# Copies moved from ScalarE to VectorE, up products four experts ahead, and the norm constant inside the aggregation

## The diff under test

It has three parts. In the second cross attention VectorE copies three of four turned blocks, and ScalarE one; the fourth copy stands behind the next group's minima, and the copy of the values stands ahead of the group's third copy. In the last feed-forward four up products go ahead of the first down product, with four banks and four Silu buffers, and the choice of the top two comes behind the first hidden product. In the norms the statistics tile has three more columns (0, 0, D*EPS), set once at the start; the aggregation reads them as a further group, so that its variance holds EPS, and the step that added EPS is gone.

```diff
+F1_AHEAD = 4
@@ x1_rounds
         steps += [("x1_exp", h + n) for n in range(G4)]
+        if g > 0:
+            steps.append(("x1_copy", h - 1))
         steps.append(("x1_block", h))
...
         steps += [("x1_copy", h), ("x1_copy", h + 1)]
-        if g == G4 - 1:
-            steps += [("x1_taken", g - 2), ("x1_taken", g - 1), ("x1_copy", h + 2)]
-        else:
-            steps.append(("x1_copy", h + 2))
-            if g == 0:
-                steps.append(("x1_keyed", 3))
-            if g == 2:
-                steps.append(("x1_taken", 0))
-        steps.append(("x1_copy", h + 3))
         if g == 1:
             steps.append(("x1_valued",))
-    return steps + [("x1_block", H - 1), ("x1_back", 0), ("x1_output", G4 - 1), ("x1_taken", G4 - 1)]
+        if g == G4 - 1:
+            steps += [("x1_taken", g - 2), ("x1_taken", g - 1)]
+        steps.append(("x1_copy", h + 2))
+        if g == 0:
+            steps.append(("x1_keyed", 3))
+        if g == 2:
+            steps.append(("x1_taken", 0))
+    return steps + [("x1_block", H - 1), ("x1_copy", H - 1), ("x1_back", 0), ("x1_output", G4 - 1),
+                    ("x1_taken", G4 - 1)]
@@ order
-    for e in range(2):
+    for e in range(F1_AHEAD):
         yield ("f1_up", e)
         yield ("f1_silu", e)
+    yield ("f1_hidden", 0)
     yield ("f1_choose",)
-    yield ("f1_hidden", 0)
+    yield ("f1_hidden", 1)
     yield ("f1_gates",)
-    yield ("f1_hidden", 1)
-    for e in range(2, E + 3):
-        if e <= E:
-            yield ("f1_up", e)
-            yield ("f1_silu", e)
-        yield ("f1_down", e - 2)
-        if e <= E:
-            yield ("f1_hidden", e)
-        yield ("f1_weigh", e - 2)
+    yield ("f1_hidden", 2)
+    for e in range(E + 1):
+        yield ("f1_down", e)
+        if e + F1_AHEAD <= E:
+            yield ("f1_up", e + F1_AHEAD)
+            yield ("f1_silu", e + F1_AHEAD)
+        if e + HIDS <= E:
+            yield ("f1_hidden", e + HIDS)
+        yield ("f1_weigh", e)
@@ f1_up
-                i = banks.take(pe, ("f1_h", e), SCORES)
+                i = banks.take(pe, ("f1_h", e), F1_UPS)        # F1_UPS = (0, 1, 2, 7)
@@ GpSimd, var
-                pool.tensor_tensor(rstd[:, q:q + 1], ve[:, q:q + 1], neghalf[:, :], ALU.pow).then_inc(rstd_new, 1)
+                pool.tensor_tensor(rstd[:, q:q + 1], mv[:, q, 1:2], neghalf[:, :], ALU.pow).then_inc(rstd_new, 1)
@@ VectorE, a0_project
+                mark(dve.memset(st[:, :, 6:8], 0.0))
+                mark(dve.memset(st[:, :, 8:9], D * EPS))
@@ VectorE, var (var_both alike, for two tiles)
-                link(dve.bn_stats(st[:, q, :], src))
-                link(dve.bn_aggr(mv[:, q, :], st[:, q, :]))
-                dve.tensor_scalar(ve[:, q:q + 1], mv[:, q, 1:2], EPS, None, ALU.add).then_inc(var_new, 1)
+                link(dve.bn_stats(st[:, q, 0:6], src))
+                dve.bn_aggr(mv[:, q, :], st[:, q, :]).then_inc(var_new, 1)
@@ VectorE, var_both
                 if kind == "d1_in":
+                    dve.wait_ge(var_new, VARS[(kind,)])
@@ copied_by_vector
-    return s % G4 < 2 or s == H - 1
+    return s % G4 != 2
```

More of the change, by code:

```diff
@@ L315 @@
 YS = (5, 3, 4)
+F1_UPS = (0, 1, 2, 7)
 D1_TURN, D1_O = (6,), (5,)
@@ L398, in decoder @@
         hid = sb("hid", [P, HIDS, 512])
-        sg = sb("sg", [P, 2, 256])
+        sg = sb("sg", [P, F1_AHEAD, 256])
         acc = sb("acc", [P, QT, D])
@@ L440, in decoder @@
         y = sb("y", [P, QT, D])
-        st = sb("st", [P, QT, 6])
+        st = sb("st", [P, QT, 9])
         mv = sb("mv", [P, QT, 2])
-        ve = sb("ve", [P, QT])
         rstd = sb("rstd", [P, QT])
@@ L1036, in f1_silu @@
                 i = banks.await_full(act, ("f1_h", e))
-                if e >= 2:
-                    banks.await_read(act, ("f1_h", e - 2))
-                act.activation(sg[:, e % 2, :], PS[:, i, 0:HH * P], ACT.Silu).then_inc(sg_new, 1)
+                if e >= F1_AHEAD:
+                    banks.await_read(act, ("f1_h", e - F1_AHEAD))
+                act.activation(sg[:, e % F1_AHEAD, :], PS[:, i, 0:HH * P], ACT.Silu).then_inc(sg_new, 1)
             part = {"a0_project": a0_project, "exps": exps, "table": table, "turn": turn, "values": values, "x0_exp": x0_exp,
@@ L1114, in var @@
                 pool.wait_ge(var_new, VARS[(kind, q)])
-                pool.tensor_tensor(rstd[:, q:q + 1], ve[:, q:q + 1], neghalf[:, :], ALU.pow).then_inc(rstd_new, 1)
+                pool.tensor_tensor(rstd[:, q:q + 1], mv[:, q, 1:2], neghalf[:, :], ALU.pow).then_inc(rstd_new, 1)
             def var_both(kind):
                 pool.wait_ge(var_new, VARS[(kind,)])
-                pool.tensor_tensor(rstd[:, :], ve[:, :], neghalf[:, :].to_broadcast([P, QT]), ALU.pow).then_inc(rstd_new, 1)
+                pool.tensor_tensor(rstd[:, :], mv[:, :, 1], neghalf[:, :].to_broadcast([P, QT]), ALU.pow).then_inc(rstd_new, 1)
             def normed(kind, q):
@@ L1309, in var_both @@
                     src = [PS[:, banks.await_full(dve, ("y", kind[:2], q)), 0:D] for q in range(QT)]
-                mark(dve.bn_stats(st[:, 0, :], src[0]))
-                link(dve.bn_stats(st[:, 1, :], src[1]))
+                mark(dve.bn_stats(st[:, 0, 0:6], src[0]))
+                link(dve.bn_stats(st[:, 1, 0:6], src[1]))
                 mark(dve.bn_aggr(mv[:, 0, :], st[:, 0, :]))
-                link(dve.bn_aggr(mv[:, 1, :], st[:, 1, :]))
-                dve.tensor_scalar(ve[:, :], mv[:, :, 1], EPS, None, ALU.add).then_inc(var_new, 1)
+                dve.bn_aggr(mv[:, 1, :], st[:, 1, :]).then_inc(var_new, 1)
                 if kind == "d1_in":
+                    dve.wait_ge(var_new, VARS[(kind,)])
                     for q in range(QT):
@@ L1495, in f1_hidden @@
                     banks.await_full(dve, ("f1_y", e - HIDS))
-                dve.tensor_tensor(hid[:, e % HIDS, 0:HH * P], PS[:, i, HH * P:2 * HH * P], sg[:, e % 2, :],
+                dve.tensor_tensor(hid[:, e % HIDS, 0:HH * P], PS[:, i, HH * P:2 * HH * P], sg[:, e % F1_AHEAD, :],
                                   ALU.mult).then_inc(banks.free[i], 1)
```

## What the kernel has to compute

```python
def _layernorm(x, axis=-1, eps=1e-05):
    m = jnp.mean(x, axis=axis, keepdims=True)
    v = jnp.var(x, axis=axis, keepdims=True)
    return (x - m) / jnp.sqrt(v + eps)

# second layer's cross attention, 16 heads of 8
scores = jnp.einsum('bhnd,bhkd->bhnk', q, k) / jnp.sqrt(jnp.float32(d))
first = jnp.tanh(gate) * jnp.ones_like(scores[..., :1])
rest = jax.nn.softmax(scores[..., 1:], axis=-1)
out = jnp.einsum('bhnk,bhkd->bhnd', jnp.concatenate([first, rest], axis=-1), v)
...
# second layer's feed-forward: 8 experts (top 2) and a shared one
h = jax.nn.silu(jnp.einsum('th,eih->tei', xt, wg)) * jnp.einsum('th,eih->tei', xt, wu)
y = jnp.einsum('tei,ehi->teh', h, wd)
return jnp.einsum('te,teh->th', w, y) + shared
```

## Baseline

| | before |
|---|---|
| time, median of 3 runs | 194.68 us (193.98 to 195.59) |
| profiled execution: its time / span on its slowest core | 194.24 us / 192.3 us |
| spans of the 8 cores | 189.9 to 192.3 us |
| granted TensorE clock, mean per core | 0.985 to 1.000 |
| busy: TensorE, its weight loads | 88%, 65% |
| busy: VectorE, ScalarE, GpSimd | 61%, 44%, 23% |
| chain that ended last, by engine | TensorE 49%, issue 15%, VectorE 14%, ScalarE 8%, GpSimd 7% |

### Profiler output for the unedited kernel

One profiled execution on the slowest core, in us unless ns is written; L12 is line 12 of the kernel. 1 busy time (PEld: TensorE's weight loads), 2 busy tenths in 40 slices (PEclk: granted clock), 3 DMA queues, 4 the chain that ended last, 5 costly groups with the idle time before them and its releaser, 6 DMA issues.

```text
span 192.1 us, 4417 instructions; the slowest of 8 cores (189.9 to 192.3 us)
## 1 busy us (share of the span) xinstructions
PE 169.4 (88%) x1656; PEld 125.7 (65%) x1656; DVE 116.7 (61%) x377; ACT 85.1 (44%) x209; POOL 45.0 (23%) x66
## 2 busy tenths in 40 slices
PE   7879989977799989898998999999798988888991
PEld 7658867856479987897755434242596455577991
DVE  0288998880876468555398667660434776544653
ACT  2146778873135941140401645568201677515220
POOL 8177294100300101288490000000013000020001
PEclk9999999999999999999999699999999999999999
DMA  4800746008940000000000000000000000000000
GB/s 143 262 7 3 257 183 231 0 3 276 297 181 5 0 0 0 3 3 0 2 3 0 0 5 0 0 0 5 0 0 3 0 0 3 0 3 0 2 0 14
DMA packets 1284, 9.11 MB, mean 47 GB/s; under 512 B 240, under 2 KB 496, under 8 KB 752
## 3 DMA queue, kind: packets, MB, share of 16 engines
q1 hardware_dynamic: 1264, 8.84, 13.6%
HBM read 8.77 MB, written 0.07 MB: 46 GB/s over the span
## 4 chain that ended last, share of the span: by engine, by line
PE 49%; issue 15%; DVE 14%; ACT 8%; POOL 7%; DMA 5%; SPq 0%; POOLq 0%; DVEq 0%; ACTq 0%
PE PS L539 38%; DMA of_third<-in_third 5%; PE PS L591 3%; PE PS L841 3%; POOL QB L1104 2%; ACT PR L931 2%; POOL QB L1109 2%; DVE PR L1219 2%; DVE QB L1356 1%; DVE least L1233 1%; DVE acc L1407 1%; PE PS L753 1%; PE PS L775 1%; PE PS L552 1%; ACT PT L917 1%
## 5 line engine op out<-in xcount | busy, mean ns | idle before, releaser
L539 PE MATMUL PS<-of_second 128*128 128x128 f32 x202 | 26.9, 279 | 2.2 <-DVEq L1275 1.1
L539 PEld LDWEIGHTS PS<-of_second 128*128 128x128 f32 x202 | 24.3, 192 | 6.0 <-issue 2.4
L1254 DVE TENSOR_REDUCE d_top<-PS 128x2 f32<-128x512 f32 x32 | 20.3, 687 | 6.8 <-PE PS L539 6.5
L1115 POOL TENSOR_TENSOR rstd<-ve,neghalf 128x1 f32<-128x1 f32 x9 | 5.0, 555 | 78.7 <-DVE ve L1298 78.7
L539 PE MATMUL PS<-QB,d_qs 32*128 32x512 f32 x64 | 20.8, 671 | 0.0
L539 PE MATMUL PS<-QB,d_k 32*128 32x512 f32 x64 | 20.3, 676 | 0.3 <-DVE d_top L1254 0.3
L931 ACT ACTIVATE PR<-PR,least 128x256 f32<-128x256 f32 x32 | 16.0, 500 | 8.9 <-DVE least L1219 8.8
L539 PE MATMUL PS<-k_all,QB 128*128 128x256 f32 x64 | 16.4, 387 | 2.1 <-POOL QB L1095 1.3
L979 ACT ACTIVATE PR<-PS 128x512 f32<-128x512 f32 x16 | 9.1, 597 | 16.1 <-PE PS L539 15.9
L917 ACT COPY PT<-PS 128x512 f32<-128x512 f32 (+1 forms) x23 | 12.5, 542 | 4.5 <-PE PS L841 3.5
L539 PEld LDWEIGHTS PS<-k_all,QB 128*128 128x128 f32 x64 | 11.1, 190 | 4.3 <-POOL QB L1095 1.7
(11 more groups left out here) (210 smaller groups left out, 317.7 us busy)
## 6 DMA issues: line engine op xcount, KB each, us to landing
of_sixth<-in_sixth SPq DMA_DIRECT2D x1, 3456.0 KB, 14.6
of_fourth<-in_fourth SPq DMA_DIRECT2D x1, 2056.0 KB, 10.0
of_fifth<-in_fifth SPq DMA_DIRECT2D x1, 1057.0 KB, 6.3
of_third<-in_third SPq DMA_DIRECT2D x1, 1025.0 KB, 9.1
of_first<-in_first SPq DMA_DIRECT2D x1, 586.0 KB, 4.5
of_second<-in_second SPq DMA_DIRECT2D x1, 320.0 KB, 7.0
d_w<-in_fifth SPq DMA_DIRECT2D x16, 4.0 KB
out<-X SPq DMA_DIRECT2D x1, 64.0 KB, 1.6
```

Of the source, the lines that this page charges most:

```text
L539: return pe.matmul(o, l, r, start=start, stop=stop, skip_group_check=True)
L1115: pool.tensor_tensor(rstd[:, q:q + 1], ve[:, q:q + 1], neghalf[:, :], ALU.pow).then_inc(rstd_new, 1)
L1254: dve.tensor_reduce(d1_top[:, g % 2, qt, :, at:at + 1].rearrange("p j w -> p (j w)"), PS[:, k, :].rearrange("p (j t) -> p j t", j=2), AX.X ...
```

## Measured

Change in run time: -0.98%.

The changed kernel takes 192.93 us (median of 8 runs, 191.49 to 193.36) against 194.70 us (8 runs): 1.77 us less. The ratio of the two, with its 95% interval, is 0.9902 (0.9872 to 0.9931).

A forecast was written before the change was run, and what follows sets the result against it. The prediction took TensorE to set the time near the end, with standstills removed by the change. From 194.68 us it took 1.0 (copies), 0.9 (feed-forward) and 0.9 (norms), giving 191.9 us, range 190.5 to 193.6 us.

The forecast's parts named there:

- nearly 1.1: Norms: VectorE step of 0.153 us plus hand-over, about 0.21 us, off some six of eleven norms; taken as 0.9 us.
- net gain of 1.0 us from the moved copies: Second cross attention: TensorE's waits go as values are copied earlier, less 0.3 us given back; net 1.0 us.
- The waits that go: Second cross attention: about 1.1 us of TensorE's wait for the third group's values, and another 0.2 us in other groups.
- the price of VectorE's late copy: Second cross attention: turned block's bank and output wait for VectorE's added copy behind four minima; 0.3 us given back.
- 3.2 us in 3.6: Second cross attention: VectorE's copies and minima take 3.2 us in a group lasting some 3.6 us; fits but tight.
- The feed-forward's 0.9 us: Last feed-forward: six terms around the down products go, about 0.95 us; perhaps 0.1 us returns through top-two choice; net 0.9.
- the tail would wait no more: End of last feed-forward: with four experts ahead, the tail no longer waits for the last hidden product.
- The other side of the forecast: VectorE's late copy costs up to 0.8 us, three times, and delayed choice eats feed-forward's gain: 196.2 us; slower chance 0.04.

## Review

### Why the prediction was right, and where it was not

The forecast was 191.9 us (190.5 to 193.6), a gain of 2.8 us. The changed kernel took 192.93 us, a gain of 1.77 us, ratio 0.9902 (0.9872 to 0.9931). That is inside the range, but "faster by over 1%", which had 0.77 of the chance, was just missed: the ratio lies within 1%, which had 0.19, and its interval reaches to both sides.

The range was met in part by luck. The three gains were put at 1.0 us for the copies, 0.9 us for the feed-forward and 0.9 us for the norms. On the stretches between fixed events they were 0.23, 0.67 and 1.20 us in the whole change. So one term was far too large and one too small, and some 0.5 us went lost behind the last instruction, where the forecast had no term.

**The main cause of the gain is the norm constant**, which moved into the aggregation and so took a step out of every norm. With that part alone the kernel took 193.08 us against 194.61 us (ratio 0.9931, 0.9902 to 0.9959); the feed-forward's order alone took 194.36 us (0.9989, 0.9969 to 1.0009), the moved copies alone 195.01 us (1.0018, 1.0004 to 1.0031). The forecast gave the norms 0.9 us, from 0.21 us for each of some six on the chain; six times 0.21 is 1.26 us, and not the "nearly 1.1" that it was taken down from. From the first norm's power on GpSimd to the last one's, on a core at the same clock, the part took off 1.20 us, 0.15 to 0.21 us in six stages and 0.08 us in one. The mechanism was right, and the product as it should have come out was near: the three more columns cost the aggregation 0.014 us (0.182 to 0.196 us), where a step of 0.153 us with its hand-over went.

**The step that failed is the net gain of 1.0 us from the moved copies.** In the second cross attention VectorE, and no longer ScalarE, copies the fourth turned block of each group, so that ScalarE can copy the values earlier. The stretch of that stage fell by only 0.22 us with this part alone. Two terms were mis-sized. The waits that go were put at 1.3 us: up to the last group's scores the changed kernel won 0.83 us (10.69 us after the first scores instead of 11.52). And the price of VectorE's late copy was put at 0.3 us: it was 0.55 us in the last group alone, where the third group's output stands behind four minima (3.38 us after that group's scores instead of 2.83). With only that one copy, of the third group's fourth block (head 11), back on ScalarE the stretch fell by another 0.60 us and the kernel took 191.85 us. Counting VectorE's work per group, 3.2 us in 3.6, showed that it fits, and hid that in the last group its order puts the copy that TensorE wants next behind work that TensorE wants later.

**The feed-forward's 0.9 us was right in size for that part alone**: with four up products ahead and nothing else changed, its stretch fell by 0.93 us (16.88 to 15.95). In the whole change the stretch fell by 0.85 us, and 0.18 us of that is the norm's: 0.67 us. The 0.26 us between go with a pause of VectorE of 0.29 us ahead of the third hidden product, with nothing to wait for. With 13 memsets that nobody reads put at VectorE's start the pause left that place and the stretch went from 16.03 to 15.78 us. The forecast that the tail would wait no more held only in part: a hole of 0.27 us is left ahead of the last down product. By the order of the program that product takes the bank that the sixth expert's weighted sum frees, and on VectorE this sum stands behind the last hidden product; more banks were not tried, so this is read from the program and not shown.

**Not in the sum at all: the way from stretches to time.** From the first norm to the last the whole change takes off 2.13 us. The slowest core's span fell from 192.6 us (median of 19 runs of the kernel before) to 190.1 us (8 runs), but the time of a run went from 1.8-2.4 us over that span to 2.4-2.9 us, so some 0.5 us did not arrive. This goes with the moved copies: they show it alone (2.5 to 3.0 us in eight of ten runs), and with head 11's copy back on ScalarE it is gone (1.8 to 1.9 us). The trace shows a delay of that size right behind the last instruction: the next transfer of an instruction queue starts 0.9 to 1.3 us behind that instruction before the change and with head 11's copy back, and 1.7 to 2.1 us behind it with the whole change and with the moved copies alone. Lengthening the end of ScalarE's stream or the start of VectorE's did not remove it, and its cause is open.

The slowest core is, in the profiled runs before and after, one whose granted clock fell for a while in a self attention: to a mean of 0.66 from 105 to 110 us before (that stretch 52.84 us where other cores had 51.5), to 0.60 from 44 to 48 us after (13.80 us where others had 12.34). So some 1.3 to 1.5 us of either span come from the clock and not from the parts that were changed.

The other side of the forecast, that the late copy would hold back each group by up to 0.8 us, was right in kind at two places: the third group's output waited 0.81 us, and the turn of a block in the second group 0.16 us.

### What to carry to other kernels

Before a copy is moved to another engine, ask of each group, the last above all, what stands ahead of it in that engine's order and which of its readers comes next; a free share of the engine is no answer. A constant that can ride along in an instruction already on the chain is worth nearly the whole removed step with its hand-over (here 0.15 to 0.21 us), at every place where the step was open. And judge a part of some tenths of a us by the stretch between two fixed events on a core with an undisturbed clock, then ask separately how much of it reaches the slowest core.

### What the runs showed of the hardware

An engine can pause at a place of its instruction stream with no releaser in the profile. VectorE does so three times in the changed kernel, 0.50, 0.50 and 0.29 us on every core. On core 3 they end at 62.87, 118.25 and 179.21 us, and 0.6 to 0.7 us behind each a transfer of about 8 KB on an instruction queue starts (63.5, 118.9 and 179.8 us). With 13 memsets that nobody reads at VectorE's start all three pauses were gone and all three transfers came earlier in the program. The first pause had stood ahead of a norm's statistics: that stretch fell from 12.95 to 12.59 us, but the next one rose from 11.33 to 11.69 us, so nothing of it reached the end. Without the other two pauses the second self attention fell from 51.42 to 51.31 us and the last feed-forward from 16.03 to 15.77 us. The Trainium skill ("Runtime: NRT & Kernel Launch", section on instruction fetch mechanics) says that each engine's sequencer fetches its instructions in blocks of 256 over its own DMA queue and that crossing a block is mostly hidden. The trace fits that: the pauses move with the stream, and with the feed-forward alone such a transfer came in the same stage with no pause. But it starts behind the pause, so it is not what the pause waited for, and that the crossing makes the pause was not shown.

TensorE's granted clock fell to 0.81, between its levels of 2.4 GHz (1.00) and 1.2 GHz, and stayed there to the end of the last feed-forward, on six of eight cores with the whole change and head 11's copy back on ScalarE and on two of eight with the feed-forward reordered alone; it cost 0.91 to 1.10 us of a stretch of 15.8 to 16.0 us. The engine had been fully busy in the slices ahead, but two cores equally busy kept 1.00, and so did all eight with the 13 memsets: the busy share alone did not decide it.

The releaser named beside a wait can be wrong by a neighbour. The 0.81 us ahead of the third group's output were put down to ScalarE's copy of another output on the row of the products, and to VectorE's copy on the row of their weight loads. With VectorE's copy given back to ScalarE the wait was gone, and the output started ahead of the copy that the first row names: only the second was true.
